# Four token groups walk the chunks of I forwards and backwards in turn, and the weight splits of two steps are kept across each change of group

**Trace summary.** One profiled execution on the slowest core, in us unless ns is written; L12 is line 12 of the kernel. 1 busy time (PEld: TensorE's weight loads), 2 busy tenths in 40 slices (PEclk: granted clock), 3 DMA queues, 4 the chain that ended last, 5 costly groups with the idle time before them and its releaser, 6 DMA issues.

```text
span 1263.6 us, 23056 instructions
## 1 busy us (share of the span) xinstructions
PE 1208.8 (96%) x7104; PEld 1080.5 (86%) x7104; DVE 780.2 (62%) x1380; ACT 527.1 (42%) x1001; POOL 119.1 (9%) x207
## 2 busy tenths in 40 slices
PE   5899999899999999999999999978999999999997
PEld 4678888788888788888778888878999999999997
DVE  6766677766677776666776677545445454454543
ACT  4544444544444544444444444343333333343332
POOL 5222100001100000100000000010211112111110
PEclk8899999899999999999999999998999999999999
DMA  6598655766566568557556777375545455555530
GB/s 197 156 288 240 193 164 141 204 210 187 163 176 173 161 181 248 149 160 196 157 166 190 213 210 215 101 225 164 178 151 154 143 170 175 150 156 150 168 119 35
DMA packets 114493, 220.29 MB, mean 174 GB/s; under 512 B 26434, under 2 KB 68546, under 8 KB 114370
## 3 DMA queue, kind: packets, MB, share of 16 engines
q1 hardware_dynamic: 104960, 193.56, 52.8%
q0 software_dynamic: 8544, 23.60, 5.7%
q10 hardware_dynamic: 866, 1.66, 0.4%
HBM read 172.57 MB, written 46.14 MB: 173 GB/s over the span
## 4 chain that ended last, share of the span: by engine, by line
PE 86%; DVE 4%; ACT 3%; DMA 3%; issue 2%; SPq 2%; POOL 1%; POOLq 0%; ACTq 0%; DVEq 0%
PE ps L959 15%; PE ps L960 15%; PE ps L961 14%; PE ps L971 9%; PE ps L1105 6%; PE ps L1109 5%; PE ps L1113 4%; PE ps L1112 4%; PE ps L1107 4%; PE ps L1114 4%; PE ps L989 2%; ACT xo_hi L402 1%; DMA xst<-xg 1%; DVE xo_lo L659 1%; DVE w_lo L659 1%
## 5 line engine op out<-in xcount | busy, mean ns | idle before, releaser
L959 PE MATMUL ps<-xo_hi,w_hi 128*128 128x512 f32 x896 | 359.8, 402 | 24.0 <-DVE v L735 13.4
L960 PE MATMUL ps<-xo_lo,w_hi 128*128 128x512 f32 x896 | 354.8, 396 | 0.0
L961 PE MATMUL ps<-xo_hi,w_lo 128*128 128x512 f32 x896 | 352.1, 393 | 0.0
L959 PEld LDWEIGHTS ps<-xo_hi,w_hi 128*128 128x128 f32 x896 | 171.2, 191 | 55.7 <-DVE v L735 15.4
L961 PEld LDWEIGHTS ps<-xo_hi,w_lo 128*128 128x128 f32 x896 | 170.2, 190 | 38.0
L960 PEld LDWEIGHTS ps<-xo_lo,w_hi 128*128 128x128 f32 x896 | 171.5, 191 | 26.4
L971 PEld LDWEIGHTS ps<-t_st,bq 128*128 128x128 f32 x1024 | 158.8, 192 | 29.1 <-POOL bq L330 6.8
L659 DVE TENSOR_TENSOR hl<-h_raw,hh 128x1024 fp32r<-128x1024 f32 x64 | 78.4, 1225 | 158.8 <-ACT hh L402 158.8
L971 PE MATMUL ps<-t_st,bq 128*128 128x256 f32 x1024 | 165.3, 285 | 7.7 <-POOL bq L330 6.0
L1105 PE MATMUL ps<-wd_hl,hh 128*128 128x320 f32 x512 | 161.1, 315 | 7.8 <-DVE wd_hl L659 4.1
L659 DVE TENSOR_TENSOR w_lo<-wsum,w_hi 128x512 fp32r<-128x512 f32 x128 | 90.4, 707 | 122.4 <-ACT w_hi L402 122.3
(11 more groups left out here) (76 smaller groups left out, 1577.0 us busy)
## 6 DMA issues: line engine op xcount, KB each, us to landing
bq<-b_dram SPq DMA_DIRECT2D x992, 64.0 KB, 2.2
raw<-packed SPq DMA_DIRECT2D x64, 512.0 KB, 5.3
h_dram<-h_f SPq DMA_DIRECT2D x64, 512.0 KB, 3.7
h_raw<-h_dram SPq DMA_DIRECT2D x64, 512.0 KB, 4.1
ad_raw<-a_d SPq DMA_DIRECT2D x64, 128.0 KB, 2.8
xs<-x POOLq DMA_DIRECT2D x16, 512.0 KB, 5.2
y_out_dram<-ys POOLq DMA_DIRECT2D x30, 256.0 KB, 3.3
xst<-xg SPq DMA_DIRECT2D x14, 512.0 KB, 6.5
```

The source lines that it names most:

```text
L959: pe.matmul(bank, st[0], mv[0], start=start and kk == 0, stop=False, skip_group_check=True)
L960: pe.matmul(bank, st[0], mv[1], start=False, stop=False, skip_group_check=True)
L961: m = pe.matmul(bank, st[1], mv[0], start=False, stop=kk == 1, skip_group_check=True)
```

**Timings so far.**

| | us |
|---|---|
| median of 3 runs | 1261.6 (1258.07 to 1262.27) |
| profiled execution, its own time | 1265.23 |
| its span | 1263.6 |
| TensorE matmul busy | 1208.8 (96%) |
| VectorE busy | 780.2 (62%) |
| ScalarE busy | 527.1 (42%) |

**Computes.**

```python
x = x + lora_mlp(x)                    # x: 64 sequences x 64 tokens x 512, float32
x = x + einsum('bct,bcd->bdt', x, weights[idx])

def lora_mlp(x):                       # H = 512, I = 2048, 8 adapters of rank 16, one adapter per sequence
    gate = x @ Wg + (x @ Ag[idx]) @ Bg[idx]
    up = x @ Wu + (x @ Au[idx]) @ Bu[idx]
    h = silu(gate) * up
    return h @ Wd + (h @ Ad[idx]) @ Bd[idx]
```

**Change tried.** Odd groups walk the eight pieces (two chunks each) of I in reverse order, so the first two steps of groups 1, 2 and 3 use the chunks of the last two steps of the group before. For these six steps no weights are loaded, summed or split; the counts that the semaphores are compared with follow the number of loads. The LoRA B gathers and the stores of h follow the new chunk order. On ScalarE and VectorE the x splits of the next group move: before, ScalarE rounded blocks 0 to 3 in the last step of a group and 4 to 6 in the first step of the next; now it rounds 0 to 5 in the last step and 6 in the first.

```diff
+        def piece_of(g, k):
+            return PIECES - 1 - k if g % 2 else k
+
+        def chunk_of(s):
+            g, c = divmod(s, CH)
+            return piece_of(g, c // PIECE) * PIECE + c % PIECE
+
+        def fresh(s):
+            return s < STEPS and (s < CH or s % CH >= PIECE)
+
+        def load_no(s):
+            return s - PIECE * (s // CH)
...
             def load_w(s):
-                if s >= 2:
-                    sp.wait_ge(w_lo_done, 3 * (s - 2) + 1)
-                    sp.wait_ge(w_added, 4 * (s - 1))
-                sp.dma_start(raw[s % 2][:, :], packed[s % CH]).then_inc(w_in[s % 2], 16)
+                n = load_no(s)
+                if n >= 2:
+                    sp.wait_ge(w_lo_done, 3 * (n - 2) + 1)
+                    sp.wait_ge(w_added, 4 * (n - 1))
+                sp.dma_start(raw[s % 2][:, :], packed[chunk_of(s)]).then_inc(w_in[s % 2], 16)
...
-                if s + 2 < STEPS:
+                if fresh(s + 2):
                     load_w(s + 2)
...
             hi(eye_r[:, :], eye_f[:, :])
             for s in range(1, STEPS):
                 g, c = divmod(s, CH)
-                more = s + 1 < STEPS
                 first, last = c == 0 and g > 0, c == CH - 1 and g + 1 < GROUPS
+                more = fresh(s + 1)
+                if first:
+                    x_hi(g, 6)
                 if more:
                     w_hi_raw(s + 1)
                 keep_p1(s)
-                if first:
-                    x_hi(g, 4)
+                if last:
+                    x_hi(g + 1, 0)
                 keep_p5(s)
-                if first:
-                    x_hi(g, 5)
+                if last:
+                    x_hi(g + 1, 1)
                 if more:
                     w_hi_sum(s + 1, 0)
-                if last:
-                    x_hi(g + 1, 0)
                 keep_u2(s)
-                if first:
-                    x_hi(g, 6)
                 if more:
                     w_hi_sum(s + 1, 1)
                 if last:
-                    x_hi(g + 1, 1)
+                    x_hi(g + 1, 2)
+                    x_hi(g + 1, 3)
                 if 0 < s < PIECES:
                     b_hi(s)
                 if 5 <= c < 9 and g + 1 < GROUPS:
                     t_hi(g + 1, c - 5)
                 silu_1(s)
                 if last:
-                    x_hi(g + 1, 2)
-                    x_hi(g + 1, 3)
+                    x_hi(g + 1, 4)
+                    x_hi(g + 1, 5)
                 if STEPS - CH + 7 <= s < STEPS - CH + 14:
                     wd_hi(s - (STEPS - CH + 7))
                 silu_2(s)
...
             make_c12(0)
             for s in range(1, STEPS):
                 g, c = divmod(s, CH)
-                more = s + 1 < STEPS
                 first, last = c == 0 and g > 0, c == CH - 1 and g + 1 < GROUPS
+                more = fresh(s + 1)
                 make_h2(s - 1)
                 make_h1(s - 1)
                 if first:
-                    x_lo(g, 4)
+                    x_lo(g, 5)
+                    x_lo(g, 6)
                 if more:
                     for k in range(4):
                         w_add(s + 1, k)
                     w_lo_raw(s + 1)
-                if first:
-                    x_lo(g, 5)
+                    w_lo_sum(s + 1, 0)
+                    w_lo_sum(s + 1, 1)
                 if last:
-                    x_lo(g + 1, 0)
-                if more:
-                    w_lo_sum(s + 1, 0)
-                if first:
-                    x_lo(g, 6)
-                if last:
-                    x_lo(g + 1, 1)
-                if more:
-                    w_lo_sum(s + 1, 1)
+                    for k in range(3):
+                        x_lo(g + 1, k)
                 if 5 <= c < 9 and g + 1 < GROUPS:
                     t_mask(g + 1, c - 5)
                 if 8 <= c < 15 and g + 1 < GROUPS and c != 11:
@@ -892,7 +902,7 @@
                 if 5 <= c < 9 and g + 1 < GROUPS:
                     t_lo(g + 1, c - 5)
                 if last:
-                    x_lo(g + 1, 2)
+                    x_lo(g + 1, 3)
                 make_u3(s)
                 make_c22(s)
                 if c == 14 and g + 1 < GROUPS:
@@ -901,7 +911,7 @@
                     wd_lo(s - (STEPS - CH + 7))
                 make_c12(s)
                 if last:
-                    x_lo(g + 1, 3)
+                    x_lo(g + 1, 4)
             make_h2(STEPS - 1)
             make_h1(STEPS - 1)
             h_lo(0)
...
-                pe.wait_ge(w_lo_done, 3 * s + 1)
+                pe.wait_ge(w_lo_done, 3 * n_w + 1)
```

More of the change, by code:

```diff
@@ L185, in store_h @@
             def store_h(s):
-                g, c = divmod(s, CH)
+                g, c = s // CH, chunk_of(s)
                 sp.wait_ge(h1_done, s + 1)
@@ L213, in gather_b @@
                         sp.dma_start(bq[n % 2][r:r + RANK, b // QS, :, :].bitcast(F32).rearrange("r k c -> r (k c)"),
-                                     b_dram[k, bass.ds(slot_numbers[b], 1)].rearrange("a r c -> (a r) c"))\
+                                     b_dram[piece_of(g, k), bass.ds(slot_numbers[b], 1)].rearrange("a r c -> (a r) c"))\
                             .then_inc(bq_in[n % 4], 16)
@@ L417, in w_hi_raw @@
             def w_hi_raw(s):
-                act.wait_ge(w_in[s % 2], 16 * (s // 2 + 1))
+                act.wait_ge(w_in[s % 2], 16 * (load_no(s) // 2 + 1))
                 if s >= 2:
@@ L423, in w_hi_sum @@
             def w_hi_sum(s, half):
-                act.wait_ge(w_added, 4 * s + 3 + half)
+                act.wait_ge(w_added, 4 * load_no(s) + 3 + half)
                 a = half * 2 * WB
@@ L485, in h_hi @@
                 if n == 0:
-                    act.wait_ge(w_lo_done, 3 * STEPS)
+                    act.wait_ge(w_lo_done, 3 * (load_no(STEPS - 1) + 1))
                 if n == 1:
@@ L681, in w_add @@
                 w = [wsum[:, i * WB:(i + 1) * WB] for i in range(4)]
+                n = load_no(s)
                 if k == 0:
-                    dve.wait_ge(w_in[s % 2], 16 * (s // 2 + 1))
-                    if s:
-                        dve.wait_ge(w_hi_done, 3 * s)
+                    dve.wait_ge(w_in[s % 2], 16 * (n // 2 + 1))
+                    if n:
+                        dve.wait_ge(w_hi_done, 3 * n)
                     dve.tensor_tensor(w[0], c[3], c[2], ALU.add).then_inc(w_added, 1)
@@ L689, in w_add @@
                 if k == 2:
-                    dve.wait_ge(w_added, 4 * s + 1)
+                    dve.wait_ge(w_added, 4 * n + 1)
                     dve.tensor_tensor(w[1], w[0], c[0], ALU.subtract).then_inc(w_added, 1)
                 if k == 3:
-                    dve.wait_ge(w_added, 4 * s + 3)
+                    dve.wait_ge(w_added, 4 * n + 3)
                     dve.tensor_tensor(w[3], c[1], w[1], ALU.subtract).then_inc(w_added, 1)
             def w_lo_raw(s):
-                dve.wait_ge(w_hi_done, 3 * s + 1)
+                dve.wait_ge(w_hi_done, 3 * load_no(s) + 1)
                 lo(w_lo[s % 2][:, 0:3 * WB], raw[s % 2][:, 0:3 * WB], w_hi[s % 2][:, 0:3 * WB]).then_inc(w_lo_done, 1)
             def w_lo_sum(s, half):
-                dve.wait_ge(w_hi_done, 3 * s + 2 + half)
+                dve.wait_ge(w_hi_done, 3 * load_no(s) + 2 + half)
                 a, b = half * 2 * WB, 3 * WB + half * 2 * WB
@@ L1034, in step @@
                 new = c == 0
-                pe.wait_ge(w_lo_done, 3 * s + 1)
+                n_w = load_no(s)
+                pe.wait_ge(w_lo_done, 3 * n_w + 1)
                 if new:
@@ L1043, in step @@
                 prod(RA[par], s, A11, 0, True).then_inc(p1_done, 1)
-                pe.wait_ge(w_lo_done, 3 * s + 2)
+                pe.wait_ge(w_lo_done, 3 * n_w + 2)
                 if new:
@@ L1072, in step @@
                 pe.wait_ge(u2_kept, s + 1)
-                pe.wait_ge(w_lo_done, 3 * s + 3)
+                pe.wait_ge(w_lo_done, 3 * n_w + 3)
                 if new:
```

**Effect.** Faster: a run takes 1.5% less time than it did.

The kernel with the change takes 1241.88 us, the median of 4 runs (1240.14 to 1244.52); the kernel before, 1261.93 us, the median of 4 (1258.07 to 1263.48). The medians differ by 20 us. The ratio is 0.9849, with a 95% interval of 0.9832 to 0.9866: 1.5% faster, or 17 to 21 us.

A forecast was written before the change was run, and what follows sets the result against it. TensorE was taken to set the pace, idling at group changes for u3. Idling 13.4 plus lost clock 4.5 minus remaining waits 3 x 0.4 gave 16.7 us off 1261.6, about 1245 us, range 1240 to 1253.

The forecast's parts named there:

- What bounds the kernel: Gate-and-up steps: TensorE sets the pace, idling almost only at three group changes for u3: six waits, 13.4 us.
- The cause of the gain: At the group changes: saved bytes and ScalarE and VectorE time are not themselves on the path; x block placement counts.
- Where the x blocks go: Last step of a group: third block rounded ahead of silu_1, blocks four to six moved forward; u3 about 3 us earlier.
- The wait in the first step: First step of a group: only two low parts and no weight split remain, so its 1.3 us wait should vanish.
- What is left: At each group change: u3 comes within some 0.4 us of when TensorE wants it; 3 x 0.4 us subtracted.
- The clock: Around TensorE's three resumptions: low clock of 6.4 us, partly idle, 4.5 us counted as lost; should stay full afterwards.
- The way to a slower end: ScalarE at group changes: two x roundings before keep_u2 delay S3; 2 us more idling per change, 1268 us, slower 0.02.

**Why the prediction was nearly right in time and wrong in the cause.**

The forecast was 1245 us, range 1240 to 1253, faster with a chance of 0.93; the kernel takes 1241.9 us.

- **What bounds the kernel.** The step said that TensorE sets the pace and idles at the three group changes because u3, on VectorE, comes late. This held: those waits were 13.4 us and are 0.5 us with the change. The main cause of the shorter time is that these waits went, 12.9 us, and with them 5.7 us of low clock behind the long ones.
- **The cause of the gain.** The step said that the ScalarE and VectorE time saved by reusing splits does not lie on the path by itself, and that what counts is where the x blocks go. It failed. With the reuse alone, the x splits in their old order, the kernel took 1250.3 us (10 us faster, ratio 0.9921); with the new order alone, each step splitting its weights, 1255.6 us (6 us faster, ratio 0.9952). The idling went because both together let VectorE reach u3 in time. In the last step of a group TensorE waited 3.13 us for it before, 1.92 us with the reuse alone, because the low part in front of u3 still waited for a rounding behind silu_1; 3.08 us with the order alone, because VectorE was then busy without a pause with weight and x low parts; and 0.18 us with both. The six loads of 512 KB that are saved were not tested by themselves; in the kernel before no wait of TensorE between 210 and 770 us, and none of VectorE or ScalarE around the changes, names a transfer.
- **Where the x blocks go.** Their place does count, as the step said, but the new order alone was not what freed u3. Reuse is not the only way to do that: in the kernel before, with the low part of the third block moved from in front of u3 to a later place in VectorE's list and nothing else, this wait was 0.26 us, but the next step then waited up to 0.9 us for keep_u2, ScalarE's copy that product S3 needs, and the kernel took 1251.9 us (8 us faster, ratio 0.9933). The new order puts four low parts ahead of u3 where three stood, and so it needs the time that the reuse saves. That the forecast came close is no proof of its cause: its sum asks how much idling and low clock go, and not which part removes them.
- **The wait in the first step.** The step said that this wait of about 1.3 us vanishes because few low parts and no weight split remain. It vanished, and it vanished with either part alone. It made 4.0 of the 13.4 us, so the gains of the two parts, 10 and 6 us, share it and cannot be added.
- **What is left.** The forecast allowed 0.4 us of waiting a change and placed u3 about 3 us earlier; 0.18 us was measured, and u3 starts 3.05 us earlier.
- **The clock.** The step counted 4.5 us of lost clock, from windows in which part of the low clock fell into idle time. The starts of the matmuls give 5.7 us (7.35, 6.31 and 6.27 us for work that takes 4.73 us at full clock). This term was too small by 1.2 us, the wait that is left too large by 0.7 us.
- **The way to a slower end.** It was that two x roundings ahead of keep_u2 delay product S3. With the whole change no wait for keep_u2 shows at the group changes.

The rest is within the noise and stays unassigned: the rows give 18.6 us, the medians differ by 20.0 us, the ratio's interval is 17 to 21 us, and the spans of the two profiled executions, each about 3 us slower than its kernel's median, differ by 20.7 us. Waits at the start of the down projection fell by 1.7 us in the two profiles (7.8 to 6.1 us), but in the three other kernels, with the same code there, they are 8.2, 5.9 and 8.0 us, so that part cannot be laid to the change.

The x low parts are the longest items in the queue ahead of u3, where two of them still stand around c11: each takes 1222 ns (median of 28 in the kernel after). The Trainium skill, "VectorE: DVE Perf Modes", section "The TRN2 errata — SBUF-src ops pay a fixed extra latency per instruction", gives (N + 151) / 0.96 ns for a float32 addition of two tensors; at 1024 elements that is 1224 ns, an estimate from that page. The trace agrees, for a subtraction of that size.

**What to carry to other kernels.**

When an engine that is only 62% busy makes the bounding engine wait, read the list of work ahead of the late instruction: what stands there is either work (take it away) or a wait for a third engine (move it), and a fix of one alone may leave the other to hold it. Price a wait on TensorE with the clock that follows it: here 13.4 us of idling had 5.7 us more behind them in the profiled execution. Work that is put off rather than removed comes back in the next step, but it may cost less there: moving one low part alone gave 8 us.

**What the runs showed of the hardware beyond what was expected.**

The clock's fall is not a fixed price of a wait. In the profiled executions, behind the six waits of 3.1 us (three in the kernel before, three with the new order alone) it fell each time (0.72 to 0.87 of full over the 12 us around the resumption), which cost 1.5 to 2.6 us a fall in the kernel before; behind three equal waits of 1.92 us, with the reuse alone, it fell once (0.86) and stayed full twice (1.00); behind the waits of 1.35 us and less of the kernel with one low part moved it never fell (1.00 in every window there). Nor does it always fall during the wait: at the second change of the kernel before the first starts behind the wait stand 0.34 and 0.24 us apart, as they do at full clock in the kernel after, and starts 0.43 us apart begin only at 432.59 us, 0.8 us after TensorE resumed. The low level, 1.2 GHz, shows as 0.43 us between matmul starts, the high one, 2.4 GHz, as 0.23 us.
